# First 1024 tokens dispatched in two parts, eight tiles' rows on VectorE, and a second buffer for the last results

## What was changed

The first 1024 tokens, one part of eight tiles, become two parts of four, so there are five parts, and TensorE's ranks for the first two move into the turns of groups 2 and 3. GpSimd modulates groups 0 to 5 with four operations over four tiles each; VectorE does groups 6 and 7, with their variances, ahead of the first scores. The gathers of expert tiles 6 to 12 are made at turns 0, 5, 6 and 7, where they were at turns 0, 2, 4 and 6. The gates and gate matrices are made from tile 14 on, where it was 36. The weighting of the first half begins at turn 64 and goes two tiles a turn, and the second half has a buffer of its own over `w1_all`.

```diff
         hn = [sb(f"hn{u}", [P, 4, D]) for u in range(2)]
-        PARTS = ((0, 8), (8, 16), (16, 24), (24, 32))
+        PARTS = ((0, 4), (4, 8), (8, 16), (16, 24), (24, 32))
...
-                    g, part = t // 4 - 2, t % 4
-                    if g >= 0:
-                        if part == 0:
-                            refined(e, g)
-                        for n in ((), (0,), (1, 2), (3,))[part]:
-                            row_modulated(e, 4 * g + n)
+                    b, part = (t - 12) // TPB, (t - 12) % TPB
+                    if b >= 0:
+                        if part < 3:
+                            refined(e, b, part)
+                        elif part < 7:
+                            for k in range(2 * part - 6, 2 * part - 4):
+                                group_modulated(e, 2 * b + k // 4, k % 4)
 
...
-                    if t == NT - 2 or t < NT - 2 and n >= 0 and n % 4 == 3:
+                    if n >= 0 and n % TPB == TPB - 1:
...
             pairs_of = h_all[:, :, :].rearrange("p n d -> p (n d)")[:, 0:NT // 2 * 2 * D].rearrange("p (n d) -> p n d", d=2 * D)
+            pairs_last = w1_all[:, :, :].rearrange("p a f -> p (a f)")[:, 0:NT // 2 * 2 * D].rearrange("p (n d) -> p n d", d=2 * D)
+            pairs = (pairs_of, pairs_last)
             TC = 2
             NCH = NT // 2 // TC
             LOOPS = 1
-            FROM = 65
+            FROM = 63
             RANKED = 9
             LISTED = RANKED + 1
             PAD_AT = LISTS[2] - 1
-            CHOSEN = 36
+            BEHIND = {0: 6, 5: 8, 6: 10, 7: 12}
+            CHOSEN = 14
             GATED = CHOSEN + 2
             d_ld = [[sem(f"m_d_ld{h}{c}") for c in range(NCH)] for h in range(2)]
             a_g0, v_g1, v_gb, v_out = sem("m_a_g0"), sem("m_v_g1"), sem("m_v_gb"), sem("m_v_out")
-            d_out = [sem(f"m_d_out{c}") for c in range(NCH)]
+            d_out = sem("m_d_out")
             a_gt, t_z = sem("m_a_gt"), sem("m_t_z")
...
             def fetch(e, h, c):
                 first = 2 * (h * TH + c * TC * P)
-                e.dma_start(pairs_of[:, chunk(c), :], y_scr[first:first + 2 * TC * P, :].rearrange("(n p k) d -> p n (k d)", p=P, k=2)).then_inc(d_ld[h][c], 16)
+                e.dma_start(pairs[h][:, chunk(c), :], y_scr[first:first + 2 * TC * P, :].rearrange("(n p k) d -> p n (k d)", p=P, k=2)).then_inc(d_ld[h][c], 16)
...
             def store(e, h, c):
                 first = h * TH + c * TC * P
                 e.wait_ge(v_out, h * NCH + c + 1)
-                e.dma_start(of[first:first + TC * P, :].rearrange("(n p) d -> p n d", p=P), pairs_of[:, chunk(c), 0:D]).then_inc(d_out[c], 16)
+                e.dma_start(of[first:first + TC * P, :].rearrange("(n p) d -> p n d", p=P), pairs[h][:, chunk(c), 0:D]).then_inc(d_out, 16)
...
-            def modulated_rows(e, n):
-
-                e.wait_ge(p_h2, n + 1)
+            def modulated_rows(e, g):
+
+                if g < GP:
+                    e.wait_ge(p_h2, g + 1)
+                else:
+                    e.wait_ge(v_h2, g - GP + 1)
...
-            def refined(e, g):
-
-                mine = slice(4 * g, 4 * g + 4)
-                e.wait_ge(v_gs, g + 1)
-                noted_here(e.tensor_scalar(var2[:, mine], mv2[:, mine, 1], EPS, None, ALU.add))
+            def refined(e, b, step):
+
+                mine = slice(TPB * b, TPB * (b + 1))
+                if step == 0:
+                    e.wait_ge(v_gs, b + 1)
+                    noted_here(e.tensor_scalar(var2[:, mine], mv2[:, mine, 1], EPS, None, ALU.add))
+                    kept_here(e)
+                    noted_here(e.tensor_scalar(rstd2[:, mine].bitcast(I32), var2[:, mine].bitcast(I32), -0.5, float(0x5f3759df), ALU.mult, ALU.add))
+                    kept_here(e)
+                noted_here(e.tensor_tensor(newt[:, mine], rstd2[:, mine], rstd2[:, mine], ALU.mult))
                 kept_here(e)
-                noted_here(e.tensor_scalar(rstd2[:, mine].bitcast(I32), var2[:, mine].bitcast(I32), -0.5, float(0x5f3759df), ALU.mult, ALU.add))
+                noted_here(e.tensor_tensor(newt[:, mine], newt[:, mine], var2[:, mine], ALU.mult))
                 kept_here(e)
+                noted_here(e.tensor_scalar(newt[:, mine], newt[:, mine], -0.5, 1.5, ALU.mult, ALU.add))
+                kept_here(e)
+                noted_here(e.tensor_tensor(rstd2[:, mine], rstd2[:, mine], newt[:, mine], ALU.mult))
+                kept_here(e)
+
+            def rows_of_group(g):
+                return h_all[:, 4 * g:4 * g + 4, 0:D]
+
+            def of_rows(t, g, step):
+
+                return strided(t, 0, [[step, 4], [0, D]])
+
+            def of_batch(t, g):
+                return strided(t[:, g // 2, :], 0, [[0, 4], [1, D]])
+
+            def group_modulated(e, g, k):
+
+                mine = rows_of_group(g)
+                if k == 0:
+                    e.tensor_tensor(mine, x_all[:, 4 * g + 1:4 * g + 5, :], of_rows(mv2[:, 4 * g, 0:1], g, 2), ALU.subtract).then_inc(p_mu, 1)
+                    return
+                e.wait_ge(p_mu, 3 * g + k)
+                if k == 1:
+                    e.tensor_tensor(mine, mine, of_rows(rstd2[:, 4 * g:4 * g + 1], g, 1), ALU.mult).then_inc(p_mu, 1)
+                elif k == 2:
+                    e.tensor_tensor(mine, mine, of_batch(cb_bc, g), ALU.mult).then_inc(p_mu, 1)
+                else:
+                    e.tensor_tensor(mine, mine, of_batch(sb_bc, g), ALU.add).then_inc(p_h2, 1)
+
+            def last_refined(e):
+
+                mine = slice(TPB * (B - 1), NT)
+                kept(e)
+                noted(e.tensor_scalar(var2[:, mine], mv2[:, mine, 1], EPS, None, ALU.add))
+                kept(e)
+                noted(e.tensor_scalar(rstd2[:, mine].bitcast(I32), var2[:, mine].bitcast(I32), -0.5, float(0x5f3759df), ALU.mult, ALU.add))
                 for step in range(3):
-                    noted_here(e.tensor_tensor(newt[:, mine], rstd2[:, mine], rstd2[:, mine], ALU.mult))
-                    kept_here(e)
-                    noted_here(e.tensor_tensor(newt[:, mine], newt[:, mine], var2[:, mine], ALU.mult))
-                    kept_here(e)
-                    noted_here(e.tensor_scalar(newt[:, mine], newt[:, mine], -0.5, 1.5, ALU.mult, ALU.add))
-                    kept_here(e)
-                    noted_here(e.tensor_tensor(rstd2[:, mine], rstd2[:, mine], newt[:, mine], ALU.mult))
-                    kept_here(e)
-
-            def row_modulated(e, n):
-                mine, b = h_all[:, n, 0:D], n // TPB
-                e.tensor_scalar(mine, x_all[:, n + 1, :], mv2[:, n, 0:1], rstd2[:, n:n + 1], ALU.subtract, ALU.mult).then_inc(p_mu, 1)
-                e.wait_ge(p_mu, 2 * n + 1)
-                e.tensor_tensor(mine, mine, cb_bc[:, b, :], ALU.mult).then_inc(p_mu, 1)
-                e.wait_ge(p_mu, 2 * n + 2)
-                e.tensor_tensor(mine, mine, sb_bc[:, b, :], ALU.add).then_inc(p_h2, 1)
+                    kept(e)
+                    noted(e.tensor_tensor(newt[:, mine], rstd2[:, mine], rstd2[:, mine], ALU.mult))
+                    kept(e)
+                    noted(e.tensor_tensor(newt[:, mine], newt[:, mine], var2[:, mine], ALU.mult))
+                    kept(e)
+                    noted(e.tensor_scalar(newt[:, mine], newt[:, mine], -0.5, 1.5, ALU.mult, ALU.add))
+                    kept(e)
+                    noted(e.tensor_tensor(rstd2[:, mine], rstd2[:, mine], newt[:, mine], ALU.mult))
+
+            def last_modulated(e, g):
+                mine = rows_of_group(g)
+                kept(e)
+                noted(e.tensor_tensor(mine, x_all[:, 4 * g + 1:4 * g + 5, :], of_rows(mv2[:, 4 * g, 0:1], g, 2), ALU.subtract))
+                kept(e)
+                noted(e.tensor_tensor(mine, mine, of_rows(rstd2[:, 4 * g:4 * g + 1], g, 1), ALU.mult))
+                kept(e)
+                noted(e.tensor_tensor(mine, mine, of_batch(cb_bc, g), ALU.mult))
+                kept(e)
+                e.tensor_tensor(mine, mine, of_batch(sb_bc, g), ALU.add).then_inc(v_h2, 1)
 
...
+                modulated_rows(e, g)
                 for n in range(4):
-                    modulated_rows(e, 4 * g + n)
                     mm = e.transpose(whole(pT)[:, n * P:(n + 1) * P], h_all[:, 4 * g + n, 0:D], ident[:, :])
                 mm.then_inc(t_t2, 1)
...
-                if g >= 2:
+                if g >= 4:
                     summed(e, g - 2)
-                for p in range(len(PARTS)):
-                    if g == last_group(p) + 3:
-                        ranked(e, p)
+                if g == 6:
+                    ranked(e, 2)
                 hidden(e, g, 1)
                 if g >= 1:
                     partial(e, g - 1)
+                if g in (2, 3):
+                    ranked(e, g - 2)
                 hidden(e, g, 2)
+                if g in (1, 2):
+                    summed(e, g - 1)
                 hidden(e, g, 3)
 
...
```

(98 more changed lines are left out.)

## The computation

```python
mod = (_silu(L0_c) @ L0_wmod).reshape(L0_c.shape[0], 6, 1, -1)
sa, ca, ga, sb, cb, gb = (mod[:, 0], ..., mod[:, 5])
...
h = _layernorm(x) * (1 + ca) + sa
x = x + ga * attention(h)                 # softmax over a band of at most 60 positions each side
h = _layernorm(x) * (1 + cb) + sb         # "the rows" below
score = relu(h @ rw1 + rb1) @ rw2 + rb2   # (4096, 8)
_, topi = top_k(score, 2)
gate = softmax(where(mask, score, -inf))
for e in range(8):
    y = relu(h @ W1[e] + b1[e]) @ W2[e] + b2[e]
    out = out + gate[:, e:e + 1] * y
return x + gb * out
```

## Baseline

| what | value |
|---|---|
| time, median of 3 runs | 506.12 us (504.81 to 506.81) |
| the profiled execution: time, span | 506.4 us, 504.6 us |
| busy PE, DVE, ACT, POOL | 447.3, 372.0, 360.5, 370.7 us |
| dispatches (L1559) | 64, 991 ns each, 63.4 us busy |
| scatters of results (L1593) | 72, 995 ns each, 71.7 us busy |
| GpSimd on 128x512 (L337) | 1042 ns each |
| granted TensorE clock in 480 to 490 us, 490 to 505 us | 0.59, 0.82 |

### One profiled run, no edit

The page is one execution under the profiler, slowest core; times in us unless marked ns, Lnnn a source line. Parts: engine busy times, 40 slices in busy tenths (PEclk is TensorE's granted clock), DMA queues, the critical chain, the costliest instruction groups (busy, mean ns, idle before and its releaser), DMA issues.

```text
span 504.6 us, 17063 instructions
## 1 busy us (share of the span) xinstructions
PE 447.3 (89%) x5386; PEld 357.5 (71%) x5386; DVE 372.0 (74%) x1021; ACT 360.5 (71%) x1521; POOL 370.7 (73%) x592
## 2 busy tenths in 40 slices
PE   7998999999999999999989999718999999999807
PEld 6565776676776767776765454618989999999806
DVE  6778999999999999999990267544685555545654
ACT  4677999999999999999986665313555658777800
POOL 6984665569899898989877887777677777774610
PEclk9999999999999999999999999776999999999958
DMA  8482111111111141141022101314333222226146
GB/s 227 112 229 75 56 33 35 45 44 44 45 28 39 45 147 45 34 117 45 23 88 61 43 28 53 91 48 109 90 106 99 88 87 88 88 89 212 59 137 191
DMA packets 61521, 41.95 MB, mean 83 GB/s; under 512 B 8911, under 2 KB 57335, under 8 KB 61307
## 3 DMA queue, kind: packets, MB, share of 16 engines
q1 hardware_dynamic: 55834, 31.69, 22.9%
q0 software_dynamic: 4352, 8.99, 5.0%
q10 hardware_dynamic: 1248, 0.20, 0.2%
HBM read 26.54 MB, written 14.31 MB: 81 GB/s over the span
## 4 chain that ended last, share of the span: by engine, by line
PE 37%; ACT 18%; DVE 17%; issue 12%; POOL 12%; DMA 2%; DVEq 1%; SPq 1%; ACTq 0%; POOLq 0%
ACT pr L1029 18%; PE pAm L1859 11%; DVE nmax L1095 7%; POOL xs L1559 6%; PE pSpm L1867 6%; PE pScm L1867 6%; PE pS L1057 3%; PE pO L900 3%; PE pRF L911 2%; DVE prT L925 2%; DVE prT L1103 2%; POOL h_all L1363 1%; DVE oT L945 1%; DMA x_all<-in_L_attn_x 1%; POOL hn L355 1%
## 5 line engine op out<-in xcount | busy, mean ns | idle before, releaser
L1029 ACT ACTIVATE pr<-pS,nmax 128x152 f32<-128x152 f32 x512 | 192.0, 395 | 11.5 <-DVE nmax L1095 11.5
L1633 ACT ACTIVATE act<-pAm,w1t 128x128 f32<-128x128 f32 x288 | 82.4, 371 | 64.6 <-PE pAm L1859 63.7
L1029 ACT ACTIVATION_READ_ACCUMULATOR pr<-pS,nmax 128x1 f32 x512 | 109.5, 214 | 0.0
L1057 PE MATMUL pS<-kT,qbd 64*128 64x152 f32 x1024 | 100.6, 315 | 1.2 <-ACT pr L1029 0.8
L1095 DVE TENSOR_REDUCE nmax<-pS 128x4 f32<-128x608 f32 x128 | 96.3, 752 | 3.0 <-PE pS L1061 1.4
L1593 POOL DMA_INDIRECT y_scr<-ys,si x72 | 71.7, 995 | 28.5 <-issue 15.6
L1103 DVE STREAM_TRANSPOSE prT<-pr 128x640 f32<-128x640 f32 x96 | 81.1, 845 | 4.5
L1057 PEld LDWEIGHTS pS<-kT,qbd 64*128 64x128 f32 x1024 | 71.7, 186 | 15.8 <-ACT pr L1029 1.1
L1859 PE MATMUL pAm<-hgT,w1t 128*128 128x128 f32 x576 | 79.6, 283 | 0.9 <-DVE w1t L1727 0.8
L1559 POOL DMA_INDIRECT xs<-h_all,pos_i x64 | 63.4, 991 | 19.4 <-issue 17.7
L1859 PEld LDWEIGHTS pAm<-hgT,w1t 128*128 128x128 f32 x576 | 73.2, 199 | 1.4 <-DVE w1t L1727 1.2
(11 more groups left out here) (290 smaller groups left out, 729.6 us busy)
## 6 DMA issues: line engine op xcount, KB each, us to landing
vrep<-v_scr SPq DMA_DIRECT2D x132, 64.0 KB, 1.9
hg<-xs SPq DMA_DIRECT2D x72, 65.0 KB
h_all<-y_scr SPq DMA_DIRECT2D x16, 256.0 KB, 5.0
v_scr<-h_all SPq DMA_DIRECT2D x8, 256.0 KB, 2.6
out<-h_all SPq DMA_DIRECT2D x16, 128.0 KB, 1.8
x_all<-in_L_attn_x SPq DMA_DIRECT2D x3, 512.0 KB, 6.4
w_all<-in_L_ffn_W SPq DMA_DIRECT2D x2, 768.0 KB, 4.7
w_all<-in_L_ffn_W SPq DMA_DIRECT2D x3, 512.0 KB, 6.0
```

The costliest lines, as they stand in the source:

```text
L1029: e.activation(pr[:, hg, q * WIN + EDGE:q * WIN + EDGE + SPAN], scored(j, gi)[:, lo:lo + SPAN], ACT.Exp, bias=nmax[:, k:k + 1], scale=-1.0 ...
L1057: e.matmul(scored(j, gi)[:, n * BANK + f * SPAN:n * BANK + (f + 1) * SPAN], qbd[j % RING][of_head, a, x + f, :], kT[of_head, bass.ds(tok + ...
L1633: e.activation(ac(u)[:, k, :], pU[u % W][:, k, :], ACT.Relu, bias=w1t[u // 2 % 4][:, u % 2, FF + D + k:FF + D + k + 1]).then_inc(a_up.sem, 1)
```

## On the chip

Run time went up by 0.93%.

The changed kernel took 510.96 us (median of 10 runs, 508.38 to 512.29), the kernel before 506.0 us (10 runs beside it). The ratio is 1.0093, with a 95% interval of 1.0071 to 1.0116: slower by 0.9%. In the experiment that puts both rows and gathers back, two of twelve executions (512.57 and 513.56 us) fell in a slower state of the chip, and its time is the median of the other ten; the kernel before beside it is treated alike. The profiled execution took 511.57 us, with a span of 509.8 us.

What follows compares the result with a forecast made beforehand. Three stretches set the end: first dispatch, TensorE's wait for tile 8, and the second fetch. Gains of 8 us there and 3 at the end made 11, less 1.5 held back: 496.5 us, between 490.5 and 503.

Steps and rivals of the forecast that it cites:

- VectorE's work: Before the first scores: VectorE does eight tiles' rows, 14 small and eight wide operations, taking 9.5 us behind the last moments.
- TensorE's stand for the ranks: In the router: TensorE's queue stands some 6 us for the first ranks, and the router ends that much later.
- The earlier dispatch: At the first dispatch: it begins near 289.5 us, 6 us earlier, of which 3.5 us are left at tiles 8 to 15.
- The late gathers: Before expert tile 8: TensorE does three more tiles' downs and ups first, 5.5 us, less about 1 for the late router.
- The end: After the experts: two-at-a-time weighting lets the second fetch wait for the last scatter alone, 3 us gained.
- The way to slower: VectorE's work and TensorE's wait delay the router, tiles 8 to 15 get positions after 320 us: 510 us; slower, chance 0.04.

## Review

### Why the prediction was wrong

Predicted was 496.5 us, 490.5 to 503, faster; measured was 510.96 us, slower by 0.93%. The main cause is VectorE's work on the rows of the last eight tiles ahead of the first choices of experts: TensorE's queue stood 10.70 us for the ranks that follow from these choices, and everything behind came later. With those rows back on GpSimd and all else as changed, that stand was 0.69 us and the kernel took 500.39 us, 10.6 us less than the changed kernel's 510.96 and 5 us less than before. With the rows left on VectorE but put behind the choices of the first two parts it took 503.55 us, 7.4 less.

Stages are counted below from the last moments, the `BATCH_NORM_AGGREGATE` that VectorE does right before this work (273.31 us before, 272.86 after).

**VectorE's work was taken as 9.5 us and took 15.2.** This is the first term that failed. The prediction priced 14 small operations at 0.27 us and eight wide ones at 0.7, as if nothing ran beside them. Alone they are cheaper than that: with GpSimd held back until they were done, it was 8.6 us from the last moments to the first scores, small operations took 0.17 us each and wide ones 0.69. In the changed kernel GpSimd ran its own wide operations at the same time. Five of VectorE's small ones, each with two inputs, took 0.89 to 1.04 us, two with one input 0.59 and 1.31, each ending with GpSimd's, and the first wide one took 1.58. In sum these eight took 6.55 us longer than alone, and the whole difference is 6.6. The page "SBUF — State Buffer" of the Trainium skill, section "SBUF: two separate sides", says that the two engines share a port pair as an exclusive lock, which a VectorE operation needs when it has two inputs in SBUF and GpSimd reads SBUF too, or when it runs in a two-port mode. The trace agrees with the first half: the five with two inputs were held up beside GpSimd's tensor-tensor operations, and beside its memset, which reads nothing, such operations took 0.17 us. Beside the same memset one with a single input took 1.31 us, until the memset ended, which fits the second half; in which mode it ran the trace does not show. With GpSimd held back the kernel took 507.42 us, 3.5 us less.

**TensorE's stand for the ranks was taken as 6 us and was 10.70, and its clock was left out.** The ranks of the first part stood in TensorE's queue in the turn of group 2, so the router stopped until VectorE had chosen. Behind the stand, from 291 to 300 us, the granted clock was 0.50, where it was 1.00 in all of 280 to 300 us before, and two matmuls of 128x512 took 2.06 us instead of 1.10. The page "TensorE: Matmul & The Clock Gate" of the Trainium skill, section "What's actually happening", says that the clock falls to its lower level behind idle time; the trace agrees. With both the long operations and the stand in front, the first expert matmuls came at 334.80 us instead of 321.69.

**The earlier dispatch was lost at the tiles behind it.** The prediction had the first dispatch 6 us earlier and 3.5 us left at tiles 8 to 15. (Its own terms, 273.5 + 9.5 + 5.5, put the first dispatch at 288.5 us, and it wrote 289.5.) From the last moments the first dispatch was 2.0 us earlier, and that of tiles 8 to 15 was 3.4 us later (47.0 against 43.6), since their positions wait for groups 2 and 3, which stood behind the late router. With the rows on GpSimd the first dispatch does not come earlier either: it is 24.2 us behind the last moments, where it was 22.3 before, since GpSimd sends it behind its rows. Only with the rows on VectorE behind the choices did both come earlier, at 10.7 and 41.2 us. The split into two parts wasn't tried alone. With rows and gathers both put back, which leaves it with GpSimd's wide operations and the end, the kernel took 504.1 us, 1.1 less than the kernel before beside it, and the end alone gave 3.0; so the split shows no gain there.

**The late gathers were taken as a gain of 5.5 us, and cost 6.8.** The change copies the gathered rows of expert tiles 8 to 12 up to three turns later, so that TensorE does other tiles' matmuls before it asks for data that is still on its way. The mechanism was right, and it was applied to the wrong state. They help when TensorE is at the experts before tile 8's data: with the rows on GpSimd, the kernel took 500.39 us with the late gathers and 504.1 with the early ones. In the changed kernel TensorE came 13.1 us later, the data was no longer what it waited for, and the gather stood in VectorE's queue behind work on the list of expert tiles and matrix copies. Such work had cost nothing while TensorE waited 11.73 us for data; VectorE itself then stood 7.88 us. Nothing of it was in my sum. The wait became 5.16 us, for VectorE, and the low clock followed it (eight matmuls in 2.05 us instead of 1.06). With the early gathers alone put back the changed kernel took 504.14 us, 6.8 us less.

These two costs overlap: 10.6 and 6.8 us are not to be added, as putting both back gives 504.1 us and not 493.6.

**The end was right.** Predicted were 3 us. The changes at the end alone, on the kernel before, gave 502.52 us, 3.0 less (by the 95% interval 0.3 to 3.5); in the changed kernel, the time from TensorE's last `down` to the end of the span went from 27.3 to 24.2 us. The way was the one predicted: the second fetch no longer waits for the combining and the stores of the first half, and starts 1.4 us behind the end of the last scatter (491.88 to 493.26). It was not the whole of what was there: VectorE began the last expert result at 488.21, 2.6 us behind the end of TensorE's last down (the second matmul of an expert) at 485.62, because it does two tiles' combining ahead of it. Before, that result was begun in time (477.36, with the last down ending at 477.26). In the changed kernel GpSimd waited 0.71 us for it before its last pair of scatters.

In sum, from the last moments on: the last down 8.8 us later, and 3.1 us back at the end, is the 5.6 us by which the spans differ there; the medians differ by 5.0.

The way to slower that the prediction named was this one, VectorE's work and the wait for ranks delaying the router, for 510 us. It had a chance of 0.04, since the margin was worked out from operations as they are alone, with no price for what runs beside them or for an in-order queue that is blocked.

### What to carry to other kernels

Before moving work to an engine that has idle time, look at whose queue waits behind it and at what the other engine does at that moment: here 8.6 us of operations became 15.2, and TensorE's queue stood 10.70 us. Work that costs nothing while another engine waits for data starts to cost when that wait is removed, so a deferral that saves time behind an early stage can cost more behind a late one (3.7 us saved, 6.8 lost). When a change has several parts, price each for the state in which the others leave the kernel.

### What the runs showed of the hardware

- A VectorE operation with two inputs in SBUF and 8 elements a partition takes 0.17 us beside an indirect DMA or a memset of GpSimd. With 4 to 32 elements it takes 0.83 to 1.14 us when it starts 0.1 us or more inside GpSimd's 128x512 tensor-tensor operation, and ends 0.01 to 0.05 us behind it. Two that started within 0.01 us of such an operation took 0.19 us.
- A `TENSOR_REDUCE` of VectorE to 128x4 took 0.18 or 0.19 us inside the same kind of operation of GpSimd.
- A single-input `TENSOR_SCALAR` of 128x8 takes 0.17 us beside an indirect DMA. It took 0.59 us when it started inside a 128x512 tensor-tensor operation of GpSimd, and 1.31 us when it started inside GpSimd's memset of 128x2048; both times GpSimd's operation ended 0.02 us ahead of it.
- Behind a stand of TensorE of 5.16 us, eight matmuls took 2.05 us instead of 1.06, with a granted clock of 0.50; behind one of 0.81 us they took 1.16, with a granted clock of 1.00 in the stretch from 340 to 360 us.
